# Attention and FFN kernel: the residual sum moved to GpSimd, the preparation split in two, the DRAM scratch doubled

## The diff under test

- `early` no longer fills the two `stack` buffers with ones on GpSimd for the unused scratch slots; a small tile `free_rows` is filled, and its writes to the scratch stand in `late`, behind the x loads of batches 0 and 1.
- The bias is loaded broadcast to all partitions by a DMA. `x_all` is no longer loaded: GpSimd writes `x_in + bias` of batch b into it at step b-3, and `added` is gone.
- `late` is split: a phase `middle` ahead of step -2 (absolute sums, thresholds, small rows, ternary W_proj), and `late` behind step -2 on all engines but SyncE. Eight copies of `mix`, the three of w1_gate, w1_up and w1_down, that of w0_fc, `turned_proj` and `shift_cols` go from VectorE to ScalarE; the loads on ScalarE's queue go to `early`.
- Both scratches get two halves, by the parity of the batch, and the write waits for the reads two batches back. The first stack read of step i now stands behind the shift rows of batch i+1 in the queue.

```diff
 @early.engine("sync")                     # prepare
-        sp.wait_ge(stacks_set, 3)
-        for side in range(2):
-            for parity in range(2):
-                sp.dma_start(scratch[side, parity, USED:SLOTS, :, :]..., core.stack[0][...]...)
 @late.engine("sync")
+        sp.wait_ge(free_rows_set, 1)
+        for odd in range(2):
+            sp.dma_start(scratch[odd, :, :, USED:SLOTS, :, :].rearrange("e a s q n -> (s q) (e a) n"),
+                         free_rows[:, :].unsqueeze(1).broadcast_to([P, 4, TOK])).then_inc(free_slots_written, 16)
...
-        for k in range(core.x_all_loads):
-            sp.dma_start(to[:, k * tiles:(k + 1) * tiles, :], x[:, k * tiles:(k + 1) * tiles, :])...
 @early.engine("scalar")
+        act.dma_start(core.b0_out[:, :], w["b_out"]....broadcast_to([P, D])).then_inc(load_bias, 16)
...
+    @late.engine("scalar")
+        act.wait_ge(cols_ready, 1)
+        for c in range(4):
+            act.activation(shift_cols[:, c, :], ones[:, :], ACT.Copy, scale=core.cols[:, 4 + c:5 + c])...
+        act.wait_ge(proj_scaled, 4)
+        act.activation(turned_proj[:, :, :]..., bank[3][:, :], ACT.Copy).then_inc(copied, 1)
+        for d in range(HD):
+            act.activation(core.mix[:, :, :]...[:, :, :, d], mixed, ACT.Copy).then_inc(copied, 1)
+        act.wait_ge(fc_turned, 1)
+        act.activation(core.w0_fc[:, :, :]..., bank[2][:, :], ACT.Copy).then_inc(copied, 1)
+        act.wait_ge(ffn1_turned, 1)
+        for k, to in enumerate((core.w1_gate, core.w1_up, core.w1_down)):
+            act.activation(to[:, :, :]..., bank[(4, 5, 1)[k]][:, 0:3 * D], ACT.Copy).then_inc(copied, 1)
 @early.engine("gpsimd")
-        for stack in core.stack:
-            pool.memset(stack[:, :, :, :].rearrange("p e r n -> p (e r n)"), 1.0).then_inc(stacks_set, 1)
+        pool.memset(free_rows[:, :], 1.0).then_inc(free_rows_set, 1)
...
+        pool.wait_ge(load_bias, 16)
 # attention, sync
-                wait_apart(sp, stacked[0], times(i, 1, n) * (16 * reads))
-                wait_apart(sp, stacked[1], times(i, 1, n) * (16 * reads))
+                wait_apart(sp, stacked[0], times(i, 0, n) * (16 * reads))
+                wait_apart(sp, stacked[1], times(i, 0, n) * (16 * reads))
...
-                wait_apart(sp, parts_written, times(i, 2, n) * (16 * writes))
-                stack_in(b, i, on, 0)
             if on(1):
                 shift_rows_in(i.plus(1), 0)
             if on(2):
+                wait_apart(sp, parts_written, times(i, 2, n) * (16 * writes))
+                stack_in(i.plus(2), i, on, 0)
                 stack_in(i.plus(2), i, on, 1)
 # attention, gpsimd
-            pool.wait_ge(core.x_all_loaded, 16 * core.x_all_loads)
-            wait(pool, y_ready, times(i, -2, n))
-            pool.tensor_tensor(added[:, :, :], core.x_all[:, i.plus(-1).number(), :, :],
+            pool.wait_ge(x_loaded[b.odd], (b.half + 1) * 16)
+            pool.tensor_tensor(core.x_all[:, b.number(), :, :], x_in[b.odd][:, :, :],
                                core.b0_out[:, :].unsqueeze(1).broadcast_to([P, TILES, D]),
...
-            if on(-1):
-                add_bias(i)
+            if on(3):
+                add_bias(i.plus(3))
 # program
     attn0.at(-4, -3)
-    if kind in ("sync", "scalar"):
+    if kind == "sync":
         late.begin(kind, eng)
-        final("sync", early, free_slots_written=64)
+        final("sync", early, free_slots_written=32)
         attn0.at(-2)
     else:
+        if kind in ("tensor", "vector"):
+            middle.begin(kind, eng)
         attn0.at(-2)
         late.begin(kind, eng)
-    final("tensor", late, late_taken=1)
+    final("tensor", late, late_taken=1, copied=COPIES["ffn1"])
     attn0.at(-1)
 # build
-    in_stack_order = nc.dram_tensor("score_parts0", (2, 2, SLOTS, TILE_ROWS, TOK), BF16, kind="Internal").ap()
-    by_slot = nc.dram_tensor("score_parts1", (2, USED, P, TOK), BF16, kind="Internal").ap()
+    in_stack_order = nc.dram_tensor("score_parts0", (2, 2, 2, SLOTS, TILE_ROWS, TOK), BF16, kind="Internal").ap()
+    by_slot = nc.dram_tensor("score_parts1", (2, 2, USED, P, TOK), BF16, kind="Internal").ap()
```

More of the change, by code:

```diff
@@ L37 @@
 SHIFTS_AT = 2 * TOK
+COPIES = {"proj": 1, "mix": 1 + HD, "fc": 2 + HD, "ffn1": 5 + HD}
 class Slots:
@@ L207, in prepare @@
     bank = core.bank
-    early, late = Phase(core, "early"), Phase(core, "late")
+    early, middle, late = Phase(core, "early"), Phase(core, "middle"), Phase(core, "late")
     def sb(name, shape, dt=FP32):
@@ L226, in prepare @@
     ones = sb("ones", [P, P])
+    free_rows = sb("free_rows", [P, TOK], BF16)
     totals = sb("totals", [P, 2])
@@ L233, in prepare @@
     ident_step = early.sem("ident_step")
-    stacks_set = early.sem("stacks_set")
+    load_bias = early.sem("load_bias")
+    free_rows_set = early.sem("free_rows_set")
+    zeros_set = early.sem("zeros_set")
     free_slots_written = early.sem("free_slots_written")
@@ L242, in prepare @@
     load_rest = late.sem("load_rest")
-    sums_ready = late.sem("sums_ready")
-    gamma_total = late.sem("gamma_total")
-    gamma_step = late.sem("gamma_step")
+    sums_ready = middle.sem("sums_ready")
+    gamma_total = middle.sem("gamma_total")
+    gamma_step = middle.sem("gamma_step")
     below_ready = late.sem("below_ready")
@@ L249, in prepare @@
     small_turned = late.sem("small_turned")
-    ffn0_turned = late.sem("ffn0_turned")
+    proj_turned = late.sem("proj_turned")
+    fc_turned = late.sem("fc_turned")
+    shift_cols_ready = late.sem("shift_cols_ready")
+    copied = late.sem("copied")
     ffn1_turned = late.sem("ffn1_turned")
@@ L274, in _ @@
         sp.dma_start(core.w1_out[:, :], w["w_out1"]).then_inc(load_rest, 16)
-        x = w["x"].rearrange("b (t p) d -> p (b t) d", p=P)
-        to = core.x_all[:, :, :, :].rearrange("p b t d -> p (b t) d")
-        tiles = core.n * TILES // core.x_all_loads
-        for k in range(core.x_all_loads):
-            sp.dma_start(to[:, k * tiles:(k + 1) * tiles, :], x[:, k * tiles:(k + 1) * tiles, :]).then_inc(core.x_all_loaded, 16)
     @early.engine("scalar")
     def _(act):
-        pass
-    @late.engine("scalar")
-    def _(act):
+        act.dma_start(core.b0_out[:, :], w["b_out"].rearrange("(a p) -> a p", a=1).broadcast_to([P, D])).then_inc(load_bias, 16)
         act.dma_start(raw_rows[0:4, :], w["ln_w"].rearrange("(c p) -> c p", p=P)).then_inc(load_rest, 16)
@@ L296, in _ @@
         act.dma_start(raw_int[:, 2, :, :], w["w_down"].rearrange("p (c d) -> p c d", c=3)).then_inc(load_ffn1, 16)
+    @late.engine("scalar")
+    def _(act):
+        act.wait_ge(cols_ready, 1)
+        for c in range(4):
+            act.activation(shift_cols[:, c, :], ones[:, :], ACT.Copy, scale=core.cols[:, 4 + c:5 + c]).then_inc(shift_cols_ready, 1)
+        act.wait_ge(proj_scaled, 4)
+        act.activation(turned_proj[:, :, :].rearrange("p c d -> p (c d)"), bank[3][:, :], ACT.Copy).then_inc(copied, 1)
+        mixed = bank[1][:, 128:384].rearrange("p (g h) -> p h g", h=HEADS)
+        for d in range(HD):
+            act.activation(core.mix[:, :, :].rearrange("p h (g d) -> p h g d", d=HD)[:, :, :, d], mixed,
+                           ACT.Copy).then_inc(copied, 1)
+        act.wait_ge(fc_turned, 1)
+        act.activation(core.w0_fc[:, :, :].rearrange("p c d -> p (c d)"), bank[2][:, :], ACT.Copy).then_inc(copied, 1)
+        act.wait_ge(ffn1_turned, 1)
+        for k, to in enumerate((core.w1_gate, core.w1_up, core.w1_down)):
+            act.activation(to[:, :, :].rearrange("p c d -> p (c d)"), bank[(4, 5, 1)[k]][:, 0:3 * D],
+                           ACT.Copy).then_inc(copied, 1)
     @early.engine("gpsimd")
@@ L335, in _, with ternary @@
         dve.wait_ge(load_rope, 16)
-    @late.engine("vector")
-    def _(dve):
[L339 to L347, removed]
+    def ternary(dve, k, raw):
+        flat = raw[:, :, :].rearrange("p c d -> p (c d)")
+        dve.scalar_tensor_tensor(flat, flat, bounds[:, 0, k:k + 1], below[:, k, :, :].rearrange("p c d -> p (c d)"),
+                                 op0=ALU.is_gt, op1=ALU.subtract).then_inc(ternary_ready, 1)
+    @middle.engine("vector")
+    def _(dve):
         dve.wait_ge(load_ffn0, 32)
@@ L364, in _ @@
         dve.wait_ge(gamma_step, 3)
[L365 to L377, removed]
+        dve.tensor_scalar(below[:, 1, :, :], raw_proj[:, :, :], bounds[:, 1, 1:2], None, ALU.is_lt).then_inc(below_ready, 1)
+        dve.wait_ge(below_ready, 1)
+        ternary(dve, 1, raw_proj)
+    @late.engine("vector")
+    def _(dve):
+        dve.tensor_scalar(below[:, 0, :, :], raw_fc[:, :, :], bounds[:, 1, 0:1], None, ALU.is_lt).then_inc(below_ready, 1)
+        dve.wait_ge(proj_turned, 1)
         dve.wait_ge(cols_ready, 1)
@@ L381, in _ @@
                               ALU.mult).then_inc(proj_scaled, 1)
-            dve.tensor_scalar(shift_cols[:, c, :], ones[:, :], core.cols[:, 4 + c:5 + c], None,
-                              ALU.mult).then_inc(proj_scaled, 1)
```

(65 more changed lines are left out.)

25 lines of the change are left out of this document (8 added, 17 removed).

## The computation

```python
x = L0_attn_x                                    # 32 batches, 256 tokens, 128 features, float32
x = _layernorm(x + _L0_attn_ref(x, w_qkv, w_out, b_out))            # 16 heads of 8, rope, softmax, + b_out
x = _layernorm(x + _L0_ffn_ref(x, W_fc, ln_w, ln_b, W_proj))        # ternary weights, gelu, layernorm
x = _layernorm(x + _L1_attn_ref(x, ln_g, ln_b, W_kv, W_x, W_xa, W_out))  # q = k, heads mixed by W_x
x = _layernorm(x + _L1_ffn_ref(x, w_gate, w_up, w_down))            # int32 weights / 127, silu gate
...
return jnp.einsum('bsd,ed->bse', out, w_out) + b_out   # the end of _L0_attn_ref
```

## Where the time went without the edit

| what | value |
|---|---|
| time, median of 3 runs (lowest to highest) | 1572.06 us (1568.82 to 1572.24) |
| time of the profiled execution | 1572.87 us |
| its span | 1571.1 us |
| TensorE busy | 1482.0 us, 94% |
| VectorE busy | 1205.6 us, 77% |
| ScalarE busy | 1045.4 us, 67% |
| GpSimd busy | 973.0 us, 62% |
| mean granted TensorE clock | 0.976 |
| L744, one GpSimd operation of 128x512 (the split has five of such a size for each batch) | 1271 ns |
| landing after issue: score_parts, stack, x_in (medians of the span) | 2.3, 3.9, 3.7 us |
| issue of the ten score_parts writes of batch 0 | from 30.06 to 36.64 us |
| `x_all` loads: issue of the four, median landing | from 13.63 to 26.43 us, 11.4 us |

### One profiled run, no edit

The page is one execution under the profiler, slowest core; times in us unless marked ns, Lnnn a source line. Parts: engine busy times, 40 slices in busy tenths (PEclk is TensorE's granted clock), DMA queues, the critical chain, the costliest instruction groups (busy, mean ns, idle before and its releaser), DMA issues. The chain is left out here.

```text
span 1571.1 us, 55259 instructions
## 1 busy us (share of the span) xinstructions
PE 1482.0 (94%) x17644; PEld 1135.1 (72%) x17644; DVE 1205.6 (77%) x3356; ACT 1045.4 (67%) x2564; POOL 973.0 (62%) x1161
## 2 busy tenths in 40 slices
PE   3899999999999899988999999999999999998998
PEld 2444444444444379977888889888888989897997
DVE  6688888888888558886777878888788878864666
ACT  0377777777777678866767777777777777774332
POOL 5355556565656047786787778777787778762222
PEclk8799999999999799997999999999999999999999
DMA  7444454444444200122222222222222222200121
GB/s 191 133 121 132 122 135 128 128 125 129 133 125 125 59 25 34 37 75 72 88 77 77 67 87 74 80 74 77 80 80 78 67 87 74 77 29 28 60 67 51
DMA packets 175168, 137.83 MB, mean 88 GB/s; under 512 B 13868, under 2 KB 144056, under 8 KB 175096
## 3 DMA queue, kind: packets, MB, share of 16 engines
q1 hardware_dynamic: 174128, 136.30, 30.1%
q10 hardware_dynamic: 968, 0.60, 0.2%
HBM read 68.95 MB, written 54.79 MB: 79 GB/s over the span
## 5 line engine op out<-in xcount | busy, mean ns | idle before, releaser
L918 DVE TENSOR_REDUCE shifts<-bank 128x2 bf16<-128x512 f32 x1024 | 690.8, 688 | 168.3 <-PE bank L1067 165.5
L865 ACT ACTIVATE probs<-bank 128x512 f32<-128x512 f32 x1024 | 577.0, 594 | 125.4 <-PE bank L1053 120.8
L1015 PE MATMUL bank<-values,probs 64*128 64x129 f32 x8192 | 579.4, 277 | 3.9 <-DVE o_even L885 0.7
L1015 PEld LDWEIGHTS bank<-values,probs 64*128 64x128 f32 x8192 | 526.7, 188 | 30.7 <-issue 10.7
L1053 PE MATMUL bank<-stack 49*128 49x256 bf16 x2048 | 367.4, 275 | 9.2 <-DMA stack<-shift_rows 7.8
L1067 PE MATMUL bank<-stack 48*128 48x256 bf16 x2048 | 363.4, 276 | 9.3 <-DVE shifts L918 7.0
L666 POOL TENSOR_TENSOR values<-mix,v_in 128x1024 f32<-128x1024 f32 x128 | 301.7, 2358 | 0.0
L675 POOL TENSOR_TENSOR o_odd<-o_odd,scaled 128x256 f32<-128x256 f32 x224 | 163.1, 728 | 160.9 <-ACT scaled L789 160.6
L1053 PEld LDWEIGHTS bank<-stack 49*128 49x128 bf16 x2048 | 165.8, 95 | 95.3 <-issue 36.5
L789 ACT ACTIVATE scaled<-bank,recips 128x128 f32<-128x128 f32 x448 | 138.0, 358 | 88.3 <-DVE recips L912 88.3
L1067 PEld LDWEIGHTS bank<-stack 48*128 48x128 bf16 x2048 | 157.5, 96 | 31.8 <-DVE shifts L918 18.8
(11 more groups left out here) (169 smaller groups left out, 2159.0 us busy)
## 6 DMA issues: line engine op xcount, KB each, us to landing
stack<-score_parts SPq DMA_DIRECT2D x64, 512.0 KB, 3.9
stack<-score_parts SPq DMA_DIRECT2D x256, 96.0 KB
score_parts<-parts SPq DMA_DIRECT2D x256, 64.0 KB, 2.1
score_parts<-parts SPq DMA_DIRECT2D x128, 96.0 KB, 2.3
score_parts<-parts SPq DMA_DIRECT2D x64, 192.0 KB, 2.3
x_in_f<-x_all SPq DMA_DIRECT2D x64, 128.0 KB, 2.0
score_parts<-parts SPq DMA_DIRECT2D x64, 128.0 KB, 2.3
x_in<-in_L_attn_x SPq DMA_DIRECT2D x32, 128.0 KB, 3.7
```

The source lines that it names most:

```text
L865: act.activation(probs[:, s % RING, :, :].rearrange("p t n -> p (t n)"), s2[s % 2][:, :], ACT.Exp, scale=scale).then_inc(exp_done, 1)
L918: dve.tensor_reduce(shifts[:, :, hf, col], s1_bank(s)[:, :].rearrange("p (t n) -> p t n", t=TILES), op=ALU.max, axis=AX.X, negate=True).th ...
L1015: return pe.matmul(pv_bank(h)[:, q * (D + 1):(q + 1) * (D + 1)], probs[rows, h % RING, t, q * P:(q + 1) * P], values[b.odd][rows, t, h, :] ...
```

## On the chip

The edit hardly moved the run time (-0.46%).

The change makes the kernel faster by half a per cent: 1563.49 us, the median of 8 runs (1561.82 to 1565.61), against 1571.62 us, the median of 8 runs of the kernel before (1568.82 to 1575.96). The ratio is 0.9954 with a 95% interval of 0.9940 to 0.9968, and the difference of the medians is 8.1 us. The profiled execution took 1561.98 us with a span of 1560.0 us, so the two profiled spans differ by 11.1 us.

What follows compares the result with a forecast made beforehand. The prediction took TensorE to bound nearly the whole span, with only the start movable: step -1 13.7 us earlier, nothing in the steady loops, so 1572 - 14 = 1558 us, with 1552 to 1565 us for 8 times in 10.

Steps and rivals of the forecast that it cites:

- TensorE bounds the span, and the change acts at its start: Whole span: TensorE busy 821.77 of 840 us in the second attention, no matmul removed; only the start before 58.26 us moves.
- The x transposes 6.6 us earlier: Start: x loads issued at about 2.3 us, landing 3.7 us later; TensorE starts at about 6.5 us instead of 13.14 us.
- The writes follow the split at once: Start, SyncE's queue: batch 0's split ends near 19 us, its writes follow; first stack read at about 27.5 instead of 38.11 us.
- The late weights end near 30 us: Start: TensorE leaves the late weights at about 30 instead of 44.75 us; step -1 starts near 31 us, 13.7 us less.
- The doubled scratch lets step 0 keep the gain: Start: batch 1's parts go out during step -1, so step 0 keeps the gain, near 44.5 us.
- Step 0 at 44.5 us: Start: step 0, with the first second-pass scores, begins near 44.5 us instead of 58.26 us.
- Nothing in the steady loops: Steady loops of the attentions: no change expected, as the queue waits for engines there, not for the scratch.
- The strongest opposite case of the prediction: Stack read behind shift rows lands late; TensorE waits 0.3 us in 60 steps, 18 us, giving 1576 us; slower: chance 0.02.
- The sum: Whole kernel: 1572 - 14 = 1558 us, all of the gain from the start.

## Review

### Why the prediction was right in its direction and too large in its size

The forecast was 1558 us, 14 us below, with 1552 to 1565 us as the range. The kernel took 1563.49 us, 8.1 us below. In what follows, the old order is the first stack read ahead of the shift rows in SyncE's queue, as in the kernel before; half clock is 1.2 instead of 2.4 GHz; step -1 is the last step ahead of step 0, from its first scores on; and the fill and the load are GpSimd's 7 us fill of the stacks and the 4 MB load of x. The main cause of the gain is that the first batch's scores reach TensorE earlier, since GpSimd's fill no longer holds the x loads and the 4 MB load no longer stands in the queue ahead of the first writes; step 0 starts 9.6 us earlier. With fill and load put back, the kernel with the old order took 1563.2 instead of 1555.5 us. The main cause of the shortfall is the new order of SyncE's queue. It made the first attention's loop 5.4 us longer than before in 20 steps, and 7.2 us longer than with the old order put back, where the kernel took 1555.5 us. The start also gained 4.1 us less than forecast. That the time still lies in the range is in part luck: a gain of 6.9 us between the layers in the profiled executions, which the prediction did not have, stands against the two.

- **TensorE bounds the span, and the change acts at its start.** Right. TensorE's busy time changed by 4.5 us of 1482; the start gained 9.6 us.
- **The x transposes 6.6 us earlier, as the x loads need not wait for the fill.** The mechanism is shown: with the fill put back, the time rises by 4.9 us (from 1555.5 to 1560.4 us, both with the old order). The size was wrong: 3.7 us, from 13.14 to 9.42 us. The step that failed was that the first weights would land as they had. TensorE could start on them at 3.64 us before and at 6.78 us after. With the fill back, so that x loads and the writes of the free slots come late, and only the loads on ScalarE's queue early, it was 5.2 us, in two kernels. So the loads on ScalarE's queue account for 1.6 us. With the x loads and free slots early as well, it was 5.5 to 5.8 us in four kernels, 0.3 to 0.6 us more; the changed kernel's own profiled execution was 1 us later than those, and why is open. The DMA engines' busy share in the first 10 us went from 0.24 to 0.69. The Trainium skill, "DMA: Bandwidth & Descriptors", section "Issuing engines are not separate DMA queues", says that DMAs started by different engines run on the same 16 DMA engines and interleave; the traces agree, with these delays.
- **The writes follow the split at once, without the 4 MB load.** Right: 0.03 us after it, instead of 4.7 us. Putting the load back beside the fill moved the first stack read by 3.6 us; putting it back in the changed kernel, with the x loads early, cost the writes 2.7 us and the total time nothing that could be measured (1563.0 us). Together, fill and load move the first score from 33.25 to 41.26 us, 8.0 us of the 11.9 us that lie between the kernel with the old order and the kernel before.
- **The late weights end near 30 us through the split and ScalarE's copies, instead of at 44.75 us.** The time was right (31.19 us), the reason only in part. Without the split the kernel was not slower (1553.7 against 1555.5 us, both with the old order of the queue), as TensorE waited for the stack read in any case, and the read went out 0.85 us earlier there. The remaining 3.9 us at the first score, from 41.26 to 45.12 us, are those in which only the kernel before was still busy with the late weights. No run took the ScalarE copies or the earlier loads alone, so which of them gives these is open.
- **The doubled scratch lets step 0 keep the gain.** It was not needed for that. With the writes waiting again for the reads of the batch just before, the kernel with the old order took 1554.5 instead of 1555.5 us, and the first exponential of step 0 came at 48.1 instead of 47.9 us.
- **Step 0 at 44.5 us.** It was 48.62 us. Of the 4.1 us, 2.6 us are the read that went out at 30.06 instead of 27.5 us, and the rest is step -1: it was sized by before, where it ran 13.8 us with 8.4 us at half clock. After, all of its 15.2 us were at half clock. In nine kernels, with one trace each, its length goes with that time, from 12.8 us with 5.6 us at half clock to 15.2 us with 15.2 us.
- **Nothing in the steady loops.** This failed, as the change also puts the first stack read behind the issue of the shift rows. It goes out 0.5 us later in each step than with the old order put back, 11.30 instead of 10.78 us into it. It then lands at 15.15 instead of 14.54 us, and the next step's first scores start 0.12 us behind that landing, at 15.27 instead of 14.80 us. The step is 15.66 us, against 15.30 us with the old order put back and 15.40 us before the change. The new order alone, in the kernel before, did the same (15.63 us, and 4.3 us more time); the old order in the changed kernel took 8.0 us off the time. The strongest opposite case of the prediction named this very mechanism, at 0.3 us for each of 60 steps; it was 0.26 us over before and 0.36 us over the old order, in the first attention only. The reason given, that the queue does not wait for the scratch there, was nearly right: with the old order, the wait of the single scratch costs 0.06 us of each step. The second attention's step, 22.1 us, has room, and did not change.
- **The sum.** From start and first loop one gets about 4 us less, and the medians differ by 8.1 us. In the profiled executions the rest lies between the layers, where they differ by 6.9 us with 17 us more at half clock in that of before. In nine traces the length of this stretch goes with that time, from 239.2 us with 20.5 us at half clock to 246.5 us with 41.0 us. Whether the changed kernel draws the better clock there more often, or by chance, is not settled; with the new order alone in the kernel before the stretch was 240.8 us, and with the old order and the wait of the single scratch 239.2 us, so the shorter one needs neither the rest of the change nor the new order.

### What to carry to other kernels

Ahead of a pipeline's first step, follow one batch through the queues: here its small writes stood ready for 4.7 us behind an x load, which itself stood behind four large ones. In an in-order queue, put the transfer that the next step waits for ahead of one that has room, even where both are ready at about the same time: here the issue of one small transfer, half a microsecond in each step, gave back more than half of the gain at the start. Where such a transfer lands on the edge of the next step, forecast its landing, and not only the engine's busy time.

### What the runs showed of the hardware

**VectorE stood still during GpSimd's fill.** In the kernel with the fill, a cast of 128x128 on VectorE that began at 1.52 us took 7.46 us, beside GpSimd's fill of the stacks from 1.68 to 8.64 us; in the changed kernel the same cast took 0.55 us. The Trainium skill, "SBUF — State Buffer", section "SBUF: two separate sides", says that VectorE and GpSimd share a port pair that is an exclusive lock: of a VectorE operation in a two-port mode and a GpSimd operation, the one that starts first has it for the whole instruction, and the other blocks. The trace agrees in that the cast ended 0.3 us after the fill. The fill is two instructions of 3.5 us each, and the cast, whose record begins before both, ended only behind the second; no run shows why.

**A small load behind large ones takes long to issue.** The x load of 128 KB took 0.38 to 0.47 us of the queue's time in most of its issues, 1.5 us at the most where no large load had just gone out, and 3.46 to 4.03 us right behind the four loads of 1 MB (before, with the load back, and with fill and load back).

**The clock fell while TensorE was busy.** In the changed kernel TensorE was busy for 8.13 of the 10 us from 10 to 20 us, and the clock was at the lower level, 1.2 GHz, from 18.4 to 28.7 us and again from 32.1 to 56.0 us, with an idle time of 2.5 us just ahead of the first score:

```profile
10.00:20.00 10.00, 8.13 (x24) 5.38 (x23) 6.78 (x14) 1.93 (x6) 4.63 (x4) 0.92 0.22 72
20.00:30.00 10.00, 7.14 (x34) 5.95 (x33) 8.99 (x15) 5.22 (x11) 9.61 (x9) 0.57 0.35 79
...
40.00:50.00 10.00, 8.02 (x38) 3.09 (x36) 8.00 (x13) 1.49 (x4) 7.08 (x7) 0.50 0.36 121
```

The columns are the window, its length, busy time and instructions of TensorE's matmuls and weight loads, VectorE, ScalarE and GpSimd, then the granted clock, the DMA share and GB/s. At half clock TensorE reads as busy for longer with the same work: the first six score matmuls took 1.03 us here, and 0.61 us at full clock in the kernel with the old order and without the split of the preparation. So its busy share hides what the clock costs; the length of step -1 shows it.
